# Attention sums of a graph network: which engine copies the next part's rows out of PSUM

## The chip, the cores and the metric

One core of one Trainium2 chip runs the kernel. The metric is the device time in microseconds (us) of one execution; lower is better.

## The reference, cut to what matters

The reference runs four graph layers over 3125 nodes of 128 features and 100000 edges. The second layer is a graph attention network with two attention layers in it, and only these two are touched:

```python
def gat_layer(x, W, att_src, att_dst, bias, src, dst, n):
    H, C = att_src.shape                                   # 4 heads of 32
    h = (x @ W).reshape(n, H, C)
    a_src = jnp.einsum('nhc,hc->nh', h, att_src)
    a_dst = jnp.einsum('nhc,hc->nh', h, att_dst)
    e = jax.nn.leaky_relu(a_src[src] + a_dst[dst], NEG_SLOPE)
    m = jax.ops.segment_max(e, dst, num_segments=n)
    ex = jnp.exp(e - m[dst])
    denom = jax.ops.segment_sum(ex, dst, num_segments=n)
    alpha = ex / denom[dst]
    out = jax.ops.segment_sum(alpha[:, :, None] * h[src], dst, num_segments=n)
    return out.reshape(n, H * C) + bias
```

## The kernel before, in words

The kernel treats attention densely: a table in DRAM holds for each source tile (25 tiles of 128 nodes) and each destination how many edges join the two, and `gat_sums` (line 1579) computes the sums over all sources with TensorE. It is called at the end of each of the two attention layers (line 1573).

Its work is cut into four parts (line 1581), each one half of the destinations (1568 columns, `HALF`) by one group of two heads. A part runs over the 25 source tiles. One tile of one part with its two heads is a *pair* `j`, so there are 100 pairs in a layer. The four engines go through the pairs in loops written out by hand, one loop an engine, tied by semaphores. In this text the steps of a pair have letters:

- **R** (`raise_half`, line 1686): ScalarE writes relu(0.8 (flat row + source score)) of the second head for half of the columns (784) to PSUM banks 4 and 5.
- **A** (`add_low`, line 1896): TensorE adds the row `low_row` on top of it, two bf16 matmuls.
- **E** (`exp_raised`, line 1695): ScalarE takes the exponential of that into SBUF.
- **K** (`exp_peak`, line 1704): ScalarE takes the exponential of the first head's half, in place.
- **W** (`weigh`, line 1768): VectorE multiplies by the edge counts, one instruction a head, 1568 columns each, so two a pair.
- **peak** (line 1763): VectorE makes the first head's argument of pair j + 2, 1568 columns.
- **S** (`sum_half`, line 1910): TensorE sums over the tile's sources, four f32 matmuls a half of the columns.
- A DMA from SyncE's queue (line 1633) loads the counts of each pair into one of two buffers.

ScalarE's order in pair j is E(j, 0), R(j, 1), K(j, 0), E(j, 1), R(j + 1, 0), K(j, 1). TensorE's is A(j, 1), S(j - 1, 0), A(j + 1, 0), S(j - 1, 1). VectorE's is W, W, peak(j + 2); its first W waits for K(j, 1).

Before a part starts, three rows of 1568 columns have to stand in all 128 partitions (`flat` twice and `steep`, double buffered by part). They are made in twelve *lifts* of 392 columns (`LIFTS = 12`, line 1585): TensorE's `lift` (lines 1855 to 1863) writes one lift into PSUM bank 6 or 7 in turn, and `lay` (lines 1645 to 1652) copies it to SBUF. Lifts 0 to 7 are two f32 matmuls each (a spread score and a subtraction), lifts 8 to 11 are one. Lift r waits until the copy of lift r - 2 has left its bank. For part 0 all twelve are done ahead of the first pair. For parts 1 to 3 they are done during the part before, two a pair: TensorE makes them at the end of its tiles t = 15 to 20, and ScalarE copies them at the end of its tiles t = 16 to 21, behind K(j, 1):

```python
if 16 <= t < 22:
    lay(i + 1, 2 * (t - 16))
    lay(i + 1, 2 * (t - 16) + 1)
```

This makes three *hand-overs* a layer, six in all, of twelve copies each, and two starts of twelve copies each: 96 copies. The semaphore `laid` that the copies raise is waited for by TensorE's lifts, by `turn_low` and `cross` (which use the same two banks), by VectorE's `turn` (line 1754) and its first peak of a part, and by ScalarE's first R of a part (line 1683).

Of the kernel before, what the change touches and what calls it, by code (L numbers as in the profile page):

```python
# [9 lines left out]
ACT = mybir.ActivationFunctionType  # L10
# [5 lines left out]
NT = -(-N_NODES // P)  # L16
# [1296 lines left out]
PIECE = HALF // 4  # L1313
# [265 lines left out]
def gat_sums(nc, m, hw, a_src, b_row, top, att_rep, hwT, low_parts):  # L1579

    parts = [(h, g) for h in range(2) for g in range(2)]
    last_pair = NT * len(parts)
    pieces = [slice(q * PIECE, (q + 1) * PIECE) for q in range(4)]
    ROUNDS = [range(0, 8), range(8, BLOCKS)]
    LIFTS = 12
    VB, EB = 4, 6
    acc, acc2, h_ = (r.rearrange("p t f -> p (t f)") for r in (m.acc[:, :, :], m.acc2[:, :, :], m.h[:, :, :]))
    with phase(nc) as (sb, ps, sem, block_):
        steep, flat = sb("steep", [P, 2, HALF]), sb("flat", [P, 2, 2, HALF])
# [11 lines left out]
        psum = ps("sums", [P, 8, 512])  # L1601
# [3 lines left out]
        made, peaked, raised, added, exped_d, exped_v, weighed, used = (  # L1605
            sem(n) for n in ("made", "peaked", "raised", "added", "exped_d", "exped_v", "weighed", "used"))
        diag_made, lifted, laid, low_turned, rowed = (sem(n) for n in ("diag_made", "lifted", "laid", "low_turned", "rowed"))
# [13 lines left out]
        def of_pair(j):  # L1621

            i, t = j // NT, j % NT
            h, g = parts[i]
            return i, h, g, t
# [9 lines left out]
        @block.scalar  # L1635
        def _(act):
            def copy_rows(j, r):

                act.wait_ge(low_turned, 2 * j + r + 1)
                if j >= 2:  # L1640
                    act.wait_ge(added, 2 * NT * (j - 1))
                cols = slice(ROUNDS[r][0] * P, (ROUNDS[r][-1] + 1) * P)
                nc.scalar.activation(low_row[:, j % 2, cols], side[0:3, 0:len(ROUNDS[r]) * P], ACT.Copy).then_inc(rowed, 1)

            def lay(j, r):

                act.wait_ge(lifted, LIFTS * j + r + 1)
                if j >= 2 and r == 0:
                    act.wait_ge(peaked, NT * (j - 1))
                    act.wait_ge(raised, 2 * NT * (j - 1))  # L1650
                into = (flat[:, j % 2, 0, :], steep[:, j % 2, :], flat[:, j % 2, 1, :])[r // 4][:, pieces[r % 4]]
                nc.scalar.activation(into, psum[:, EB + r % 2, 0:PIECE], ACT.Copy).then_inc(laid, 1)

            def keep(i):

                act.wait_ge(used, NT * (i + 1))
                for q in range(4):
                    nc.scalar.activation(saved[:, pieces[q]], psum[:, q, 0:PIECE], ACT.Copy).then_inc(kept, 1)

            def bend(i):  # L1660

                act.wait_ge(biased, i + 1)
                nc.scalar.activation(body, y, ACT.Relu)
                nc.scalar.activation(tail, y, ACT.Relu, scale=-1.0).then_inc(split, 1)

            def shrink(i):

                act.wait_ge(split, 2 * i + 1)
                nc.scalar.activation(tail, tail, ACT.Exp, scale=-1.0).then_inc(split, 1)

            def put_back(i, r):

                h, g = parts[i]
                act.wait_ge(back, 2 * i + r + 1)
                rows = slice(g * 2 * HC, (g + 1) * 2 * HC)
                c0, c1 = ROUNDS[r][0] * P, min((ROUNDS[r][-1] + 1) * P, HALF)
                nc.scalar.activation(m.hT[rows, h * HALF + c0:h * HALF + c1], side[0:2 * HC, 0:c1 - c0], ACT.Copy).then_inc(put, 1)

            def raise_half(j, s):

                i, h, g, t = of_pair(j)
                if t == 0 and s == 0:
                    act.wait_ge(laid, LIFTS * (i + 1))
                if j or s:
                    act.wait_ge(exped_v, 2 * j + s)
                nc.scalar.activation(slot, flat[:, i % 2, 1, halves[s]].rearrange("p (q n) -> p q n", q=2), ACT.Relu,  # L1686
                                     bias=a_src[:, 0, t, 2 * g + 1:2 * g + 2], scale=0.8).then_inc(raised, 1)

            def exp_raised(j, s):

                i, h, g, t = of_pair(j)
                act.wait_ge(added, 2 * j + s + 1)
                if j >= 2 and s == 0:
                    act.wait_ge(weighed, 2 * j - 2)
                nc.scalar.activation(z[(2 * j + 1) % 4][:, halves[s]].rearrange("p (q n) -> p q n", q=2), slot, ACT.Exp,
                                     bias=a_src[:, 1, t, 2 * g + 1:2 * g + 2]).then_inc(exped_v, 1)

            def exp_peak(j, s):

                i, h, g, t = of_pair(j)  # L1700
                if s == 0:
                    act.wait_ge(peaked, j + 1)
                into = z[2 * j % 4][:, halves[s]]
                nc.scalar.activation(into, into, ACT.Exp, bias=a_src[:, 1, t, 2 * g:2 * g + 1]).then_inc(exped_d, 1)  # L1704

            copy_rows(0, 0)
            copy_rows(0, 1)
            for r in range(LIFTS):
                lay(0, r)
            raise_half(0, 0)  # L1710
            for j in range(last_pair):
                i, h, g, t = of_pair(j)
                exp_raised(j, 0)
                raise_half(j, 1)
                exp_peak(j, 0)
                exp_raised(j, 1)
                if j + 1 < last_pair:
                    raise_half(j + 1, 0)
                exp_peak(j, 1)
                if i:  # L1720
                    if t == 0:
                        keep(i - 1)
                    if t == 6:
                        bend(i - 1)
                    if t == 7:
                        shrink(i - 1)
                    if t == 10:
                        put_back(i - 1, 0)
                    if t == 12:
                        put_back(i - 1, 1)  # L1730
                if i + 1 < len(parts):
                    if t in (14, 15):
                        copy_rows(i + 1, t - 14)
                    if 16 <= t < 22:
                        lay(i + 1, 2 * (t - 16))
                        lay(i + 1, 2 * (t - 16) + 1)
            i = len(parts) - 1
            keep(i)
            bend(i)
            shrink(i)  # L1740
            put_back(i, 0)
            put_back(i, 1)

        @block.vector
        def _(dve):
            v = nc.vector

            def turn(j):

                h, g = parts[j]  # L1750
                tiles = slice(h * HALF // P, h * HALF // P + BLOCKS)
                if j:
                    dve.wait_ge(laid, LIFTS * j)
                v.tensor_tensor(diag[:, :, :], mid(m.ident[:, :], BLOCKS), bc(top[:, tiles, 2 * g], P), ALU.mult).then_inc(diag_made, 1)

            def peak(j):

                i, h, g, t = of_pair(j)
                if t == 0:
                    dve.wait_ge(laid, LIFTS * (i + 1))  # L1760
                if j >= 2:
                    dve.wait_ge(weighed, 2 * j - 3)
                v.scalar_tensor_tensor(z[2 * j % 4], steep[:, i % 2, :], a_src[:, 0, t, 2 * g:2 * g + 1], flat[:, i % 2, 0, :], ALU.add, ALU.max).then_inc(peaked, 1)

            def weigh(n):

# [28 lines left out]
            v.memset(ones_b[:, :], 1.0)  # L1795
            v.tensor_copy(ident_b[:, :], m.ident[:, :]).then_inc(made, 1)
            turn(0)
            peak(0)
            peak(1)
            for j in range(last_pair):  # L1800
                i, h, g, t = of_pair(j)
                dve.wait_ge(count_in[j % 2], 16 * (j // 2 + 1))
                dve.wait_ge(exped_d, 2 * (j + 1))
                if j >= 2:
                    dve.wait_ge(used, j - 1)
                weigh(2 * j)
                dve.wait_ge(exped_v, 2 * (j + 1))
                weigh(2 * j + 1)
                if j + 2 < last_pair:
                    peak(j + 2)  # L1810
                if i:
                    if t == 3:
                        divide(i - 1, 0)
                        scale(i - 1, 0)
                    if t == 5:
                        divide(i - 1, 1)
                        scale(i - 1, 1)
                        shift(i - 1)
                    if t == 8:
                        curve(i - 1)  # L1820
                if i + 1 < len(parts) and t == 12:
                    turn(i + 1)
            i = len(parts) - 1
            divide(i, 0)
            scale(i, 0)
# [341 lines left out]
```

## Time and profile before

| | us |
|---|---|
| median of three runs | 6437.29 (6426.81 to 6446.16) |
| the profiled execution | 6435.7 |
| its span, first to last instruction | 6434.4 |

| engine | busy us | share of the span |
|---|---|---|
| TensorE, matmuls (PE) | 4688.7 | 73% |
| VectorE (DVE) | 3878.8 | 60% |
| ScalarE (ACT) | 2106.9 | 33% |
| GpSimd (POOL) | 2058.3 | 32% |

The shares are means over stages with different limits. The two stretches of attention sums lie from about 2967 to 3680 us and from about 4048 to 4740 us of the span. In them GpSimd is idle.

### The profile page before, as it was taken

How to read it: one execution, taken by the hardware profiler on the slowest of the kernel's cores; microseconds unless marked ns; L12 is line 12 of the kernel's file. 1: busy time of each engine (PE TensorE's matmuls, PEld its weight loads, DVE VectorE, ACT ScalarE, POOL GpSimd, SP SyncE). 2: the span in 40 equal slices, each digit the busy share in tenths (PEclk: the TensorE clock that was granted, in tenths of full speed). 3: DMA queues.
4: the chain of work that ended last, by engine and by line, in shares of the span. 5: the costliest groups of instructions: out<-in, count | busy, mean ns of one | idle time of the engine just before them, and what ended most of it. 6: DMA issues, size and time to landing. Idle time of an engine off the chain costs nothing. (4 is left out here: it accounts for less than half of the span.)

```text
span 6434.4 us, 69569 instructions
## 1 busy us (share of the span) xinstructions
PE 4688.7 (73%) x19532; PEld 2845.4 (44%) x19532; DVE 3878.8 (60%) x4559; ACT 2106.9 (33%) x3252; POOL 2058.3 (32%) x1810
## 2 busy tenths in 40 slices
PE   2788885554777778998888899788778877444443
PEld 1255553333566654895222299222234433333333
DVE  6699995767655556887787699788850020111112
ACT  0100344440003551445888610688840003000000
POOL 0677777300666640000000000000000003777776
PEclk7599998885889889555788655688979988555555
DMA  3111444437002356553333366233346646222222
GB/s 60 14 19 36 99 120 112 113 113 288 1 17 58 91 164 212 145 162 107 115 120 117 103 202 172 85 123 119 123 152 253 249 174 180 52 53 53 53 53 56
DMA packets 634292, 730.46 MB, mean 114 GB/s; under 512 B 106363, under 2 KB 566425, under 8 KB 614727
## 3 DMA queue, kind: packets, MB, share of 16 engines
q1 hardware_dynamic: 411814, 588.06, 29.2%
q10 hardware_dynamic: 170000, 81.96, 4.4%
q0 software_dynamic: 52144, 56.00, 3.8%
q8 instruction: 208, 3.41, 0.3%
q14 instruction: 126, 1.03, 0.1%
HBM read 542.42 MB, written 183.38 MB: 113 GB/s over the span
## 5 line engine op out<-in xcount | busy, mean ns | idle before, releaser
L1211 POOL DMA_INDIRECT ring<-rel_dram,rel_pair x806 | 765.9, 950 | 3281.8 <-POOLq L68 3036.4
L786 PE MATMUL total<-to,from 128*128 128x256 f32 x2816 | 777.0, 416 | 247.6 <-DVE to L678 140.5
L1291 PE MATMUL total<-ring,onehot 128*128 128x128 f32 x1612 | 415.5, 439 | 583.8 <-DMA ring<-rel_dram,rel_pair 583.0
L523 POOL DMA_INDIRECT cells_dram<-rec,place x742 | 715.2, 964 | 226.1 <-issue 210.3
L786 PEld LDWEIGHTS total<-to,from 128*128 128x128 f32 x2816 | 521.0, 200 | 508.8 <-issue 450.7
L1009 PE MATMUL total<-to,from 128*128 128x128 f32 x2816 | 599.8, 351 | 162.4 <-issue 146.5
L927 POOL TENSOR_TENSOR to<-to,acc 128x1024 f32<-128x1024 f32 x176 | 494.5, 2810 | 661.7 <-DVE to L973 661.7
L1246 DVE TENSOR_SCALAR onehot<-iota,loc_pair 128x128 f32<-128x128 f32 x806 | 182.6, 290 | 812.5 <-PE total L1291 812.5
L1291 PEld LDWEIGHTS total<-ring,onehot 128*128 128x128 f32 x1612 | 357.2, 326 | 641.9 <-issue 641.8
L1009 PEld LDWEIGHTS total<-to,from 128*128 128x128 f32 x2816 | 469.0, 222 | 293.6 <-issue 270.2
L737 ACT ACTIVATE stage<-total 128x512 f32<-128x512 f32 x313 | 186.7, 596 | 796.6 <-PE total L786 746.9
L1910 PE MATMUL sums<-acc,hw 128*64 128x392 f32 x1600 | 405.7, 640 | 48.4 <-DVE acc L1768 48.4
L1768 DVE SCALAR_TENSOR_TENSOR acc<-h,count 128x1568 f32<-128x1568 f32 x200 | 349.3, 1788 | 150.7 <-ACT h L1704 79.7
L973 DVE TENSOR_TENSOR to<-iota,acc 128x1024 f32<-128x1024 f32 x176 | 237.5, 1349 | 318.3 <-PE total L1009 314.8
L1910 PE MATMUL sums<-p,hw 128*64 128x392 f32 x1600 | 393.9, 624 | 39.1 <-DVE p L1768 38.9
L1768 DVE SCALAR_TENSOR_TENSOR p<-acc,count 128x1568 f32<-128x1568 f32 x200 | 349.3, 1788 | 115.8 <-issue 68.5
L1997 PE MATMUL total<-strip,xl 128*128 128x512 f32 (+1 forms) x1050 | 403.6, 547 | 1.6 <-ACT xl L2004 1.6
L1563 DVE CUSTOM_DVE_ANT_0 acc<-row,mask 128x3136 f32<-128x3136 f32 x100 | 342.0, 3420 | 67.7 <-ACT mask L1493 58.8
L1686 ACT ACTIVATE sums<-flat,a_src 128x784 f32<-128x784 f32 x400 | 367.2, 918 | 13.4
L1563 DVE CUSTOM_DVE_ANT_0 dump<-row,mask 128x3136 f32<-128x3136 f32 x100 | 341.9, 3419 | 5.4 <-ACT mask L1493 4.1
L1896 PE MATMUL sums<-low_row,ones_b 3*128 3x392 bf16 x800 | 246.1, 395 | 134.9 <-ACT sums L1686 133.5
L1235 ACT ACTIVATE acc<-acc 128x512 f32<-128x512 f32 (+1 forms) x7 | 4.1, 584 | 1005.7 <-DVE acc L1259 1005.7
(372 smaller groups left out, 6971.3 us busy)
## 6 DMA issues: line engine op xcount, KB each, us to landing
strip<-ac_dram SPq DMA_DIRECT2D x100, 1600.0 KB, 6.6
count<-ac_dram SPq DMA_DIRECT2D x200, 784.0 KB, 4.2
ac_dram<-stage ACTq DMA_DIRECT2D x625, 128.0 KB
lo_row<-lo_dram SPq DMA_DIRECT2D x44, 1024.0 KB, 6.9
h<-ac_dram SPq DMA_DIRECT2D x26, 1600.0 KB, 8.2
ac_dram<-stage SPq DMA_DIRECT2D x625, 64.0 KB, 1.6
acc<-ac_dram SPq DMA_DIRECT2D x24, 1600.0 KB, 8.2
rel_dram<-rows SPq DMA_DIRECT2D x25, 1024.0 KB, 5.4
```

Source lines behind the costliest of these rows:

```text
L523: pool.indirect_dma_start(m.cells_dram[:, :], bass.IndirectOffsetOnAxis(ap=m.place[:, j:j + 1], axis=0), m.rec[:, j, :], None).then_inc(mo ...
L786: nc.tensor.matmul(total[:, at(spot, FULL)], from_[:, n % RING, u, :], to[:, n % RING, u, :, :].rearrange("p k d -> p (k d)"), start=False ...
L927: nc.gpsimd.tensor_tensor(to[:, b, :, 1, :], to[:, b, :, 0, :], bc(m.share_col[:, cols], P), ALU.mult).then_inc(weighed, 1)
L1009: nc.tensor.matmul(spots[:, at(spot), 0:P].rearrange("p o n -> p (o n)"), from_[:, n % RING, u, :], to[:, n % RING, u, 1, :], start=False, ...
L1211: pool.indirect_dma_start(ring[:, j % SLOTS, :], None, m.rel_dram[:, :], bass.IndirectOffsetOnAxis(ap=m.rel_pair[:, j:j + 1], axis=0)).the ...
L1291: last = nc.tensor.matmul(total[:, at(col, D)], onehot[:, j % U, :], ring[:, j % SLOTS, :], start=False, stop=False, skip_group_check=True)
L1563: v.tensor_tensor_reduce(dump[i % 2][:, 0:2 * HALF], row[:, k, 0:2 * HALF], mask[T % MASKS][:, 0:2 * HALF], 1.0, -BIG, ALU.add, ALU.max, t ...
L1686: nc.scalar.activation(slot, flat[:, i % 2, 1, halves[s]].rearrange("p (q n) -> p q n", q=2), ACT.Relu, bias=a_src[:, 0, t, 2 * g + 1:2 * ...
L1768: v.scalar_tensor_tensor(p[n % 4], z[n % 4], FLOOR, count[:, j % 2, :], ALU.min, ALU.mult).then_inc(weighed, 1)
L1896: last = nc.tensor.matmul(psum[:, VB + q, 0:PIECE], ones_b[:, :], low_row[:, i % 2, at0 + q * PIECE:at0 + (q + 1) * PIECE], start=False, s ...
L1910: last = nc.tensor.matmul(psum[kk * 2 * HC:(kk + 1) * 2 * HC, q, 0:PIECE], hw[:, t, 2 * g + kk, :], p[(2 * j + kk) % 4][:, piece], start=t ...
L1997: last = nc.tensor.matmul(total[:, cols], xl[:, t, :], into[:, cols], start=t == 0, stop=t == NT - 1)
```

## The change

The function `lay` moves from ScalarE's program to VectorE's, with the same waits, and the copy becomes VectorE's `tensor_copy` instead of ScalarE's `activation(..., Copy)`. For part 0 VectorE copies behind `turn(0)` and ahead of `peak(0)`. For later parts it copies two lifts behind peak(j + 2) at its tiles t = 15 to 20, where ScalarE did so at its tiles 16 to 21. `copy_rows` stays on ScalarE, and nothing changes on TensorE and SyncE.

```diff
@@ scalar
-            def lay(j, r):
-
-                act.wait_ge(lifted, LIFTS * j + r + 1)
-                if j >= 2 and r == 0:
-                    act.wait_ge(peaked, NT * (j - 1))
-                    act.wait_ge(raised, 2 * NT * (j - 1))
-                into = (flat[:, j % 2, 0, :], steep[:, j % 2, :], flat[:, j % 2, 1, :])[r // 4][:, pieces[r % 4]]
-                nc.scalar.activation(into, psum[:, EB + r % 2, 0:PIECE], ACT.Copy).then_inc(laid, 1)
...
             copy_rows(0, 0)
             copy_rows(0, 1)
-            for r in range(LIFTS):
-                lay(0, r)
             raise_half(0, 0)
...
                     if t in (14, 15):
                         copy_rows(i + 1, t - 14)
-                    if 16 <= t < 22:
-                        lay(i + 1, 2 * (t - 16))
-                        lay(i + 1, 2 * (t - 16) + 1)
@@ vector
+            def lay(j, r):
+
+                dve.wait_ge(lifted, LIFTS * j + r + 1)
+                if j >= 2 and r == 0:
+                    dve.wait_ge(peaked, NT * (j - 1))
+                    dve.wait_ge(raised, 2 * NT * (j - 1))
+                into = (flat[:, j % 2, 0, :], steep[:, j % 2, :], flat[:, j % 2, 1, :])[r // 4][:, pieces[r % 4]]
+                v.tensor_copy(into, psum[:, EB + r % 2, 0:PIECE]).then_inc(laid, 1)
...
             turn(0)
+            for r in range(LIFTS):
+                lay(0, r)
             peak(0)
...
-                if i + 1 < len(parts) and t == 12:
-                    turn(i + 1)
+                if i + 1 < len(parts):
+                    if t == 12:
+                        turn(i + 1)
+                    if 15 <= t < 21:
+                        lay(i + 1, 2 * (t - 15))
+                        lay(i + 1, 2 * (t - 15) + 1)
```

## Rows read from the trace of the kernel before

**Rows 1.** The page: busy us of an engine, share of the span, instructions.

```profile
PE 4688.7 (73%) x19532; PEld 2845.4 (44%) x19532; DVE 3878.8 (60%) x4559; ACT 2106.9 (33%) x3252; POOL 2058.3 (32%) x1810
```

**Rows 2.** Windows: stretch, length, busy PE, PEld, DVE, ACT, POOL, clock, DMA share, GB/s.

```profile
2986.20:3674.50 688.30, 580.36 (x2237) 176.57 (x2237) 540.40 (x321) 565.94 (x673) 0.00 (x0) 0.78 0.36 115
4067.60:4735.50 667.90, 552.16 (x2237) 169.79 (x2237) 540.39 (x321) 564.74 (x673) 0.00 (x0) 0.82 0.37 118
```

**Rows 3.** Timeline of ScalarE, a pair at the low clock: start, us, engine, line.

```profile
3074.29 0.92 ACT L1695 ACTIVATE acc<-sums,a_src 128x784 f32<-128x784 f32 x1 [1.06 <-PE sums L1896]
...
3081.44 0.92 ACT L1695 ACTIVATE h<-sums,a_src 128x784 f32<-128x784 f32 x1 [0.84 <-PE sums L1896]
```

**Rows 4.** Timeline of all engines, full clock: pairs 18 and 19.

```profile
3118.93 0.93 PE L1860 MATMUL sums<-hwT,att_rep 128*128 128x392 f32 x2
...
3121.76 0.50 PE L1896 MATMUL sums<-low_row,ones_b 3*128 3x392 bf16 x2
3122.19 1.54 PE L1910 MATMUL sums<-acc,hw 128*64 128x392 f32 x8
3122.30 0.91 ACT L1695 ACTIVATE acc<-sums,a_src 128x784 f32<-128x784 f32 x1 [1.07 <-PE sums L1896]
...
3123.24 0.92 ACT L1686 ACTIVATE sums<-flat,a_src 128x784 f32<-128x784 f32 x1
3124.10 0.93 ACT L1704 ACTIVATE acc<-acc,a_src 128x784 f32<-128x784 f32 x1
3124.22 0.50 PE L1896 MATMUL sums<-low_row,ones_b 3*128 3x392 bf16 x2 [0.49 <-ACT sums L1686]
...
3124.94 0.86 ACT L1652 ACTIVATE steep<-sums 128x392 f32<-128x392 f32 x2
3125.12 3.49 DVE L1768 SCALAR_TENSOR_TENSOR p<-acc,count 128x1568 f32<-128x1568 f32 x2 [1.93 <-issue]
...
3125.69 0.91 ACT L1695 ACTIVATE h<-sums,a_src 128x784 f32<-128x784 f32 x1
3126.11 1.58 PE L1863 MATMUL sums<-hwT,att_rep 128*128 128x392 f32 x4
...
3127.63 0.50 PE L1896 MATMUL sums<-low_row,ones_b 3*128 3x392 bf16 x2
3128.67 1.54 PE L1910 MATMUL sums<-p,hw 128*64 128x392 f32 x8 [0.54 <-DVE p L1768]
```

**Rows 5.** Timeline of VectorE at the second hand-over, full clock.

```profile
3303.68 3.50 DVE L1768 SCALAR_TENSOR_TENSOR p<-acc,count 128x1568 f32<-128x1568 f32 x2 [0.76 <-issue]
3307.09 1.85 DVE L1763 SCALAR_TENSOR_TENSOR acc<-steep,a_src,flat 128x1568 f32<-128x1568 f32 x1
...
3315.70 3.50 DVE L1768 SCALAR_TENSOR_TENSOR p<-acc,count 128x1568 f32<-128x1568 f32 x2 [0.76 <-issue]
...
3320.94 3.49 DVE L1768 SCALAR_TENSOR_TENSOR acc<-h,count 128x1568 f32<-128x1568 f32 x2
...
3326.77 3.49 DVE L1768 SCALAR_TENSOR_TENSOR p<-acc,count 128x1568 f32<-128x1568 f32 x2 [0.57 <-issue]
```

**Rows 6.** Instructions of line 1652 (the copies): ns min/median/max, first and last start, forms.

```profile
L1652 ACT ACTIVATE flat<-sums x64: 473/483/498, 2972.9 to 4555.6; 128x392 f32<-128x392 f32 x64
```

**Rows 7.** Groups by form: copies of VectorE out of PSUM; busy us, mean ns.

```profile
L667 DVE COPY acc<-tp 128x256 f32<-128x256 f32 x11 | 4.7, 424 | 1.6
L1299 DVE COPY top<-alike 128x1408 f32<-128x1408 f32 x1 | 1.6, 1625 | 5.2 <-PE alike L836 5.2
L1780 DVE TENSOR_TENSOR both<-sums,share 128x512 f32<-128x512 f32 x4 | 2.8, 692 | 0.1
```

**Rows 8.** Timeline at the first start: the last copies and the first peak.

```profile
2983.26 0.50 ACT L1652 ACTIVATE flat<-sums 128x392 f32<-128x392 f32 x1 [0.16 <-PE sums L1863]
...
2984.78 0.50 ACT L1652 ACTIVATE flat<-sums 128x392 f32<-128x392 f32 x1 [0.16 <-PE sums L1863]
...
2986.16 1.85 DVE L1763 SCALAR_TENSOR_TENSOR h<-steep,a_src,flat 128x1568 f32<-128x1568 f32 x1 [18.14 <-ACT flat L1652]
```

## The prediction

> **What bounds the kernel now.** I read the page's busy times first. TensorE is the busiest engine with 4688.7 us, VectorE follows with 3878.8 us and ScalarE has 2106.9 us [rows 1]. That says nothing of the place of the change, so I went to the windows of the attention sums. The hundred pairs of the first layer take 688.3 us, those of the second 667.9 us, with the same instructions. In both, ScalarE (566 and 565 us) and VectorE (540 us) are busy for some 80% of the time and TensorE for 83 to 84%, so no engine is the bound alone [rows 2]. The granted clock differs: a mean of 0.78 and 0.82 of the full 2.4 GHz, thus a mixture of its two levels. The timelines show what bounds at each level. At 1.2 GHz TensorE's order bounds: a pair takes 3081.44 - 3074.29 = 7.15 us, and ScalarE waits for TensorE's A twice in it [rows 3]. At 2.4 GHz with no lifts the W of neighbouring pairs are 5.24 and 5.83 us apart, 5.54 on average [rows 5]. That alternation is a loop of two pairs through three engines, whose links stand in rows 4: W to S 3.55, S to the next A 1.46, A to E 0.54, E to R 0.94, R to K 0.86, K to E 0.84, E to R 0.94, R to K 0.86, K to W 1.02, in sum 11.01 us, against 11.07 of the two gaps. (K to E without copies between is K to the copies, 3124.10 to 3124.94.)
>
> At a hand-over there are two regimes. While lifts 0 to 7 are made (four pairs) the loop is A(j, 1) to E 0.54, E to R 0.94, R to A 0.98, A to S 0.43, S to the lifts 1.46, two lifts 2.83 (3118.93 to 3121.76): 7.18 us a pair [rows 4]. Neither copy engine is in that loop. While lifts 8 to 11 are made and the last two copied, W starts are 6.01 us apart (3303.68 to 3315.70 for two) [rows 5]; there ScalarE has no idle time: its six steps of a pair (5.28, twice 0.94 + 0.86 + 0.84) and the two copies, which hold it for 0.75 us (3124.94 to 3125.69) [rows 4], make 6.03.
>
> **What the change takes from ScalarE.** 96 copies of 483 ns (the median of the 64 into `flat`) [rows 6]: 24 at the two starts, 72 at the six hand-overs, in 36 couples of 0.75 us. In the four pairs with a period of 7.19 us, ScalarE waits 1.07 us for A right behind [rows 4], so 24 couples were hidden and go for nothing. In the other twelve couples ScalarE was the bound, and what is late next decides.
>
> **What it adds to VectorE.** No copy of 392 columns of f32 from PSUM stands in the trace on VectorE. The nearest are 256 columns with 424 ns and 1408 with 1625 ns [rows 7]: the slope is 1201 / 1152 = 1.04 ns a column, so 392 columns cost 424 + 136 x 1.04 = 566 ns. The ends are 424 ns and the 692 ns of a product of 512 columns with a PSUM operand [rows 7]. I take 566, since 392 is nearest to 256 and the two copies are of the same kind. Back to back neighbours overlap by 0.08 us (two W of 1.79 stand as 3.49), so a couple costs 1.05 us, 0.77 and 1.30 at the ends.
>
> The Trainium skill speaks against the change here: Advanced Engine Details and Errata, section TRN2 Errata, says that ScalarE lies closer to PSUM and VectorE closer to SBUF, to be used accordingly. Its page VectorE: DVE Perf Modes, section on the TRN2 errata, has (120 + 392) / 0.96 = 533 ns for this copy and (172 + 392) / 1.2 = 470 ns on ScalarE; the trace has 483 for the latter [rows 6]. By 533 ns a couple would be 0.07 us shorter than in my sum, and the sum would be the same to 0.2 us a hand-over.
>
> **Pairs with lifts 0 to 7.** VectorE idles 1.93 us ahead of W(19) [rows 4]. Its program reaches the copies 3.41 + 1.77 = 5.18 us after W starts (W and peak less the overlaps), and two copies end at 6.23, ahead of the next W at 7.19. Does it wait for `lifted` there? The lifts end at 3121.76 [rows 4], peak(20) at 3123.11 (5.18 behind W(18), which is 7.19 ahead of W(19)): they are done. Behind the copies only the next W is queued. The lifts that wait for `laid` come 7 us apart, and their banks are free 1.9 us ahead (W(18) + 6.23 = 3124.16, the lifts at 3126.11). Cost 0. If the cover were gone, two copies would cost up to 1.05 us a pair.
>
> At the low clock A(j + 1, 1) comes behind the lifts in TensorE's order, and the next W needs E, R and K behind that A: 0.54 + 0.94 + 0.86 + 1.02 = 3.36 us for a couple of 1.05. Cost 0 as well.
>
> **The pairs after that**, worked out with the links above for the first hand-over at full clock. Two lifts of one matmul each I take at half of 2.83, 1.42.
> W(19) stays at 3125.12. E(20, 0) no longer waits for copies: 3124.94 in place of 3125.69. A(20, 1) comes 0.43 + 1.46 + 1.42 behind 3124.22: 3127.53 (before 3127.63). R(21, 0) is at 3129.01. S(19, 0) starts at 3128.67 as before, and A(21, 0) at 3130.13 (before 3130.23, a period of 6.01 behind 3124.22). K(20, 1) would allow W(20) at 3130.89, but VectorE is free at 3125.12 + 6.23 = 3131.35. W(21) again: 3137.58. For W(22) VectorE has no copies ahead: it is free at 3142.76, and K(22, 1), 0.8 us earlier than before, allows it. Then the loop of 11.01 us holds: W(23) is 3137.58 + 11.01 = 3148.59 and W(24) 3142.76 + 11.01 = 3153.77, or 3153.85 with VectorE free only then.
> Before, by the gaps of rows 5 laid on W(19): 3131.13, 3137.14, 3143.15, 3148.39, 3154.22. The difference is +0.22, +0.44, -0.39, +0.20, -0.37 us. So the change gives W(22) and W(24) some 0.4 us, takes 0.2 to 0.4 from W(21) and W(23), and the part ends on W(24). Where the clock falls before the part ends, TensorE's order counts instead, and A(22, 0) is late: S(20, 0) at 3131.35 + 3.55 and A 1.46 later, 3136.36, against 3136.24 before (two periods of 6.01 behind 3124.22): +0.1. I take three hand-overs of each kind, 3 x (-0.37) + 3 x 0.1 = -0.8 us. With 0.77 us a couple all six come out near -0.8 each, -5 in sum; with 1.30 us near +0.6, +4.
>
> **The starts.** Copies 8 to 11 alternate with the lifts, 1.52 us for two (2983.26 to 2984.78), and the last releases peak(0) [rows 8]. A copy longer by 566 - 483 = 83 ns is paid about three times: +0.25 us a layer, +0.5 in all (-0.2 to +1.3 for the ends). Copies 0 to 7 there hide under two lifts' matmuls.
>
> **Moved instructions.** The copies issue no DMA, and no queue of SyncE or GpSimd is passed. `turn`, the first peak and ScalarE's first R of a part still find `laid` raised three tiles earlier.
>
> **The sum.** -0.8 + 0.5 = -0.3 us on the profiled 6435.7, 6435.4; the median of the runs stands 1.6 us above that execution, so I forecast 6437.0.
>
> **Rivals.**
> *Relief of ScalarE.* If ScalarE's time were on the path in all 36 couples, 36 x 0.75 = 27 us would go: 6410. For it: ScalarE is the busiest but TensorE in rows 2. Against it: the 1.07 us wait [rows 4] in two thirds of the pairs. Chance 0.03.
> *The slower and farther engine.* If VectorE, late by 0.44 us at the end of the hand-over, never gave it back and each copy's extra 83 ns were paid, 6 x 0.44 + 96 x 0.08 = 10.5 us: 6447. It decides from the point where W(24), not a lead in ScalarE, ends the part. That is the skill's rule on PSUM again. Chance 0.07, still within 0.3%.
> *The clock falls earlier, slower than before.* VectorE's late W(20) and W(21) let TensorE idle longer ahead of S(20, 0): it could start at about 3133.9 and waits until 3134.9, 1.0 us against 0.6 before. If that idle time, or the mere shift of the pattern, lets the grant fall to 1.2 GHz sooner behind each hand-over, every pair so caught costs 7.15 - 5.54 = 1.6 us. It decides from two more low pairs a hand-over: 6 x 2 x 1.6 = 19 us, 6456. What speaks for it: equal work took 20.4 us more in the layer with the lower mean clock [rows 2]. Against it: TensorE idled 0.54 us or more in every such pair before and the clock held. Chance 0.08.
> *The pattern turns out kinder,* with ScalarE's lead in W(22): the same price the other way, 6418. Chance 0.05.
> *The copies don't move, or nothing comes of it:* a copy on VectorE is certain from the program; that it changes nothing is my forecast.
>
> **How the numbers follow.** The forecast has 0.77, the others 0.03, 0.07, 0.08 and 0.05. 0.3% is 19 us, about what a measurement of this kernel tells from no change (three runs lie within 19.4 us). Faster 0.07 (relief, and most of the kinder pattern), slower 0.08, the same 0.85. The range has the ends of the copy's cost (-5 to +5), the scatter of the runs about their median (-10 to +9) and part of the clock cases: 6423 to 6452.
>
> **What would show it.** Right: copies of VectorE near 566 ns; 7.19 us a pair with lifts 0 to 7 unchanged, its idle ahead of W cut from 1.93 to about 0.95 us; gaps of 6.2 us between W(19), W(20) and W(21), then about 5.2; ScalarE waiting for A in the pairs that had none; the same number of low pairs within the two layers' difference. Wrong: a pair with lifts 0 to 7 over 7.3 us; a clock mean of a layer outside 0.76 to 0.84; a copy under 424 or over 692 ns; a start over 1 us longer.

## The result, and the profile after

The changed kernel takes 6462.98 us (median of 17 runs, 6449.15 to 6472.53), beside 6443.67 us for the kernel before (17 runs, 6426.81 to 6460.61). The ratio is 1.0028 with a 95% interval of 1.0019 to 1.0037: 18 us slower. The prediction said no change, 6437.0 us with a range of 6423 to 6452, and was wrong. The profiled execution took 6463.7 us, 28.0 more than that of before, so it overstates the typical loss by some 10 us.

The page's busy times and the windows of each layer's hundred pairs, changed kernel (columns as in [rows 1] and [rows 2]; the windows run from the first peak to the last copy out of the sums, as there):

```profile
PE 4748.2 (73%) x19532; PEld 2863.2 (44%) x19532; DVE 3922.6 (61%) x4655; ACT 2071.6 (32%) x3156; POOL 2061.7 (32%) x1810
...
2984.30:3675.40 691.10, 585.56 (x2237) 176.50 (x2237) 556.75 (x357) 553.89 (x637) 0.00 (x0) 0.77 0.36 114
4068.60:4764.30 695.70, 594.84 (x2237) 178.66 (x2237) 557.08 (x358) 552.84 (x636) 0.00 (x0) 0.75 0.35 114
```

All of the loss lies here: 691.1 + 695.7 = 1386.8 us against 688.3 + 667.9 = 1356.2 [rows 2], 30.6 us more. TensorE's matmul count is the same (2237 recorded in each layer of each), yet its busy time grew by 1180.4 - 1132.5 = 47.9 us. Beside the longer busy time stands a lower granted clock: 0.77 and 0.75 in place of 0.78 and 0.82. With two levels, full and half, the time at 1.2 GHz is 2 x (1 - clock) of the length: 303 + 240 = 543 us before, 318 + 348 = 666 us after, 123 more. A pair costs 7.15 us at that level and 5.54 at the other (the prediction's numbers), so each microsecond there loses 1 - 5.54 / 7.15 = 0.225: 123 x 0.225 = 27.7 of the 30.6 us. That is an estimate: it takes all of the added time to lie in pairs without lifts, as a pair with lifts 0 to 7 takes 7.2 us at either level.

The windows from W(19) to W(30) around the six hand-overs, first the kernel before:

```profile
3125.12:3201.32 76.20, 63.48 (x245) 19.09 (x243) 58.57 (x35) 61.93 (x77) 0.00 (x0) 0.75 0.35 114
3297.67:3368.55 70.88, 55.54 (x245) 17.66 (x243) 58.56 (x35) 61.58 (x77) 0.00 (x0) 0.88 0.38 122
3468.69:3539.32 70.63, 55.70 (x245) 17.67 (x243) 58.56 (x35) 61.58 (x77) 0.00 (x0) 0.88 0.39 122
4208.02:4276.49 68.47, 53.59 (x240) 16.58 (x237) 58.50 (x36) 61.73 (x76) 0.00 (x0) 0.90 0.37 120
4374.28:4443.69 69.41, 56.56 (x240) 17.13 (x237) 58.51 (x36) 61.95 (x76) 0.00 (x0) 0.85 0.37 118
4543.38:4611.96 68.58, 51.24 (x245) 16.54 (x243) 58.55 (x36) 61.47 (x77) 0.00 (x0) 0.95 0.40 129
```

and the same pairs of the changed kernel:

```profile
3122.65:3195.23 72.58, 57.90 (x240) 17.36 (x237) 60.13 (x40) 59.83 (x70) 0.00 (x0) 0.81 0.35 113
3293.42:3369.72 76.30, 63.31 (x245) 19.12 (x243) 60.20 (x39) 59.90 (x71) 0.00 (x0) 0.75 0.36 113
3466.02:3539.46 73.44, 59.41 (x237) 18.08 (x235) 60.12 (x39) 59.83 (x70) 0.00 (x0) 0.78 0.36 112
4208.87:4283.65 74.78, 60.74 (x237) 18.40 (x235) 60.11 (x39) 59.82 (x70) 0.00 (x0) 0.76 0.35 109
4382.40:4458.64 76.24, 63.24 (x245) 19.08 (x243) 60.20 (x40) 59.92 (x71) 0.00 (x0) 0.75 0.35 113
4554.88:4628.33 73.45, 59.42 (x237) 18.09 (x235) 60.13 (x40) 59.82 (x70) 0.00 (x0) 0.78 0.36 112
```

The six sum to 424.2 us before and 446.8 after: 22.6 of the 30.6 us. A further 11.5 us stand in a stretch of the second layer's last part, which has no hand-over, between its W(5) and its W(19):

```profile
4611.96:4695.86 83.90, 63.01 (x292) 18.86 (x289) 76.03 (x46) 76.94 (x89) 0.00 (x0) 0.91 0.42 135
4628.33:4723.73 95.40, 84.24 (x297) 22.95 (x293) 76.15 (x48) 78.15 (x89) 0.00 (x0) 0.68 0.37 119
```

The first line is the kernel before. In every other profile of this case without added matmuls in that stretch, and in the first layer of this one, it takes 94.7 to 96.3 us. So most of what the two profiles differ by beyond 18 us is a lucky profile of before and no effect of the change.

In the six hand-overs the clock column goes from a mixture (0.75 to 0.95, only the first at 0.75) to 0.75 to 0.81 everywhere, while VectorE's busy time grew by 1.6 us a window and ScalarE's shrank by 1.9.

What the copies did by themselves is in VectorE's timeline at the second hand-over of the changed kernel (L1763 is W, L1749 peak, L1758 the copies):

```profile
3293.42 3.49 DVE L1763 SCALAR_TENSOR_TENSOR acc<-h,count 128x1568 f32<-128x1568 f32 x2 [0.98 <-issue]
3296.83 1.85 DVE L1749 SCALAR_TENSOR_TENSOR h<-steep,a_src,flat 128x1568 f32<-128x1568 f32 x1
3298.59 1.03 DVE L1758 COPY flat<-sums 128x392 f32<-128x392 f32 x2
3299.54 3.48 DVE L1763 SCALAR_TENSOR_TENSOR p<-acc,count 128x1568 f32<-128x1568 f32 x2
3302.94 1.84 DVE L1749 SCALAR_TENSOR_TENSOR acc<-steep,a_src,flat 128x1568 f32<-128x1568 f32 x1
3304.71 1.03 DVE L1758 COPY flat<-sums 128x392 f32<-128x392 f32 x2
3305.66 3.48 DVE L1763 SCALAR_TENSOR_TENSOR acc<-h,count 128x1568 f32<-128x1568 f32 x2
...
3310.82 3.48 DVE L1763 SCALAR_TENSOR_TENSOR p<-acc,count 128x1568 f32<-128x1568 f32 x2
...
3318.25 3.50 DVE L1763 SCALAR_TENSOR_TENSOR acc<-h,count 128x1568 f32<-128x1568 f32 x2 [2.19 <-ACT h L1695]
```

W(19) to W(22) stand 6.12, 6.12 and 5.16 us apart (before 6.01 each, [rows 5]), and a couple of copies takes 1.03 us. That is near what was computed. But then W(23) comes 7.43 us behind W(22), where before it came 5.24 behind. TensorE's waits show what lies between. The kernel before, second hand-over, the starts of S(., 0) that waited for VectorE (L1910), and the A ahead of S(21, 0), which waited for ScalarE (L1896):

```profile
3301.22 1.54 PE L1910 MATMUL sums<-acc,hw 128*64 128x392 f32 x8 [0.54 <-DVE acc L1768]
3307.23 1.54 PE L1910 MATMUL sums<-p,hw 128*64 128x392 f32 x8 [0.54 <-DVE p L1768]
3312.18 0.50 PE L1896 MATMUL sums<-low_row,ones_b 3*128 3x392 bf16 x2 [1.42 <-ACT sums L1686]
3313.24 1.54 PE L1910 MATMUL sums<-acc,hw 128*64 128x392 f32 x8 [0.56 <-DVE acc L1768]
3319.25 1.54 PE L1910 MATMUL sums<-p,hw 128*64 128x392 f32 x8 [1.33 <-DVE p L1768]
```

The changed kernel (L1897 is A, L1911 S):

```profile
3296.97 1.54 PE L1911 MATMUL sums<-acc,hw 128*64 128x392 f32 x8 [0.54 <-DVE acc L1763]
3303.08 1.54 PE L1911 MATMUL sums<-p,hw 128*64 128x392 f32 x8 [0.73 <-DVE p L1763]
3307.01 0.50 PE L1897 MATMUL sums<-low_row,ones_b 3*128 3x392 bf16 x2 [0.49 <-ACT sums L1677]
3309.19 2.82 PE L1911 MATMUL sums<-acc,hw 128*64 128x392 f32 x8 [1.68 <-DVE acc L1763]
3311.94 0.83 PE L1897 MATMUL sums<-low_row,ones_b 3*128 3x392 bf16 x2
```

Counted from W(19), TensorE does the A ahead of S(21, 0) 13.59 us behind, in place of 14.51 before: ScalarE, free of its copies, lets it go 0.92 us sooner. W(21) is 0.21 us later, and S(21, 0) 15.77 us behind W(19) in place of 15.57. So S(21, 0) waits 1.68 us in place of 0.56, while A waits 0.49 in place of 1.42. The two waits together are 2.17 us against 1.98: TensorE idles hardly more, but in one longer piece. S(21, 0) then takes 2.82 us in place of 1.54 and the next A 0.83 in place of 0.50. The granted clock was 1.00 from W(19) to 3309.19 and 0.50 from 3309.40 to 3312.70.

The same wait stands in all six hand-overs of the changed kernel, and in the third and the sixth the clock outlived it. The third:

```profile
3481.79 1.54 PE L1911 MATMUL sums<-p,hw 128*64 128x392 f32 x8 [1.68 <-DVE p L1763]
```

There the granted clock was 1.00 from W(19) to 3493.50, and 0.50 from 3493.70 to 3524.00. So the longer wait alone doesn't settle the fall. What holds in all six is that the clock has fallen by 28 us behind W(19), before W(24) ends the part. In the kernel before it did so in the first, fourth and fifth; in the others it was still 1.00 at W(24).

### The profile page after: what moved, and what is told of

Read it like the earlier page. It is cut to its first block and busy times, and to the rows that moved or that the text cites. A ratio compares the mean times of both kernels' runs of the same rounds, so it can differ in the third digit from the quotient of the medians.

```text
span 6462.4 us, 69569 instructions
## 1 busy us (share of the span) xinstructions
PE 4748.2 (73%) x19532; PEld 2863.2 (44%) x19532; DVE 3922.6 (61%) x4655; ACT 2071.6 (32%) x3156; POOL 2061.7 (32%) x1810
## 3 DMA queue, kind: packets, MB, share of 16 engines
q14 instruction: 126, 1.03, 0.1%
## 5 line engine op out<-in xcount | busy, mean ns | idle before, releaser
L1911 PE MATMUL sums<-p,hw 128*64 128x392 f32 x1600 | 420.5, 660 | 42.1 <-DVE p L1763 41.9
L1911 PE MATMUL sums<-acc,hw 128*64 128x392 f32 x1600 | 421.8, 663 | 35.3 <-DVE acc L1763 34.9
L1763 DVE SCALAR_TENSOR_TENSOR acc<-h,count 128x1568 f32<-128x1568 f32 x200 | 349.2, 1787 | 140.6 <-ACT h L1695 99.0
L1763 DVE SCALAR_TENSOR_TENSOR p<-acc,count 128x1568 f32<-128x1568 f32 x200 | 349.2, 1787 | 123.6 <-ACT acc L1695 84.9
L1897 PE MATMUL sums<-low_row,ones_b 3*128 3x392 bf16 x800 | 255.0, 407 | 127.6 <-ACT sums L1677 127.0
L692 DVE TENSOR_REDUCE top<-alike 128x4 f32<-128x512 f32 x352 | 236.4, 685 | 148.2 <-PE alike L802 146.1
```

Of the source, the lines that this page charges most:

```text
L1763: v.scalar_tensor_tensor(p[n % 4], z[n % 4], FLOOR, count[:, j % 2, :], ALU.min, ALU.mult).then_inc(weighed, 1)
L1897: last = nc.tensor.matmul(psum[:, VB + q, 0:PIECE], ones_b[:, :], low_row[:, i % 2, at0 + q * PIECE:at0 + (q + 1) * PIECE], start=False, s ...
L1911: last = nc.tensor.matmul(psum[kk * 2 * HC:(kk + 1) * 2 * HC, q, 0:PIECE], hw[:, t, 2 * g + kk, :], p[(2 * j + kk) % 4][:, piece], start=t ...
```

## Experiments

All ratios are to the kernel before, on the same chip. The windows and gaps are each from one profiled execution. Theory A: the change costs through TensorE's clock, since the first pairs without lifts come sooner and with longer waits. Theory B: the copies' own time on VectorE costs.

**Where in the hand-over.** VectorE copies lifts 0 to 7, ScalarE again 8 to 11 (`lay_act` is `lay` on ScalarE, with one more wait: for the copy ahead of it):

```diff
 scalar:
+                    if 20 <= t < 22:
+                        lay_act(i + 1, 2 * (t - 16))
+                        lay_act(i + 1, 2 * (t - 16) + 1)
 vector:
-                    if 15 <= t < 21:
+                    if 15 <= t < 19:
```

> VectorE copies lifts 0 to 7 (and all of the starts), ScalarE copies lifts 8 to 11 at the end of its tiles 20 and 21, as before. Theory A (the clock falls earlier because of the pairs from 19 on, where W(20) and W(21) are late and pair 21 has lost ScalarE's copies): the gaps of W from pair 19 are 6.0, 6.0, 6.0, 5.2, 5.8 again as before, the clock is full at the part's end in about half of the hand-overs, and the time is that of before, ratio 0.998 to 1.001. Rival B (what costs is VectorE's having copies at all, anywhere in the hand-over, or the start): the time stays that of the changed kernel, ratio 1.002 to 1.004.

Measured: 1.0009 (0.9998 to 1.0019). The gaps are 5.9, 6.2, 6.2, then 5.2 and 5.8 where the clock held (three of six, as expected), not quite those expected. By the means two thirds of the loss are gone, with eight of twelve copies still on VectorE. Rival B's 1.002 to 1.004 for "anywhere in the hand-over" lies just outside the interval; that the rest is exactly zero is not shown. In this profile the A ahead of S(21, 0) waits 1.63 us, and the clock held in three hand-overs behind it.

The converse, lifts 0 to 7 on ScalarE (`16 <= t < 20`) and 8 to 11 on VectorE (`19 <= t < 21`), which here also waits for ScalarE's copies ahead of its own:

> The converse: ScalarE copies lifts 0 to 7 at its tiles 16 to 19 as before, VectorE copies lifts 8 to 11 at its tiles 19 and 20 (and all of the starts). Theory A: gaps of W from pair 19 are 6.1, 6.1, 5.2, 5.8, 5.3, low clock at the part's end in most hand-overs, and the ratio to before is that of the change, 1.002 to 1.004. Rival B by the eight early copies: ratio 0.999 to 1.001.

Measured: 1.0034 (1.0021 to 1.0048). Gaps 6.3, 6.3, 5.2; TensorE's wait ahead of S(21, 0) is 1.88 us in its profile, or 2.23 in one hand-over. By the means, four copies a hand-over carry the whole loss; the added wait has a part in these gaps.

**Which engine's share.** The changed kernel, with ScalarE loaded as before by copies that nobody reads:

```diff
+                    if 16 <= t < 22:
+                        for k in range(2):
+                            nc.scalar.activation(both[:, (2 * t + k) % 4 * PIECE:((2 * t + k) % 4 + 1) * PIECE], flat[:, i % 2, 1, pieces[0]], ACT.Copy)
```

> The changed kernel, and ScalarE makes two more copies of 392 columns (of data that nobody reads) where it had the real ones, at its tiles 16 to 21. If the loss comes from ScalarE's being free (pair 21 runs 5.2 instead of 6.0 us and TensorE then idles sooner), the gaps return to about 6.1, 6.1, 6.0 and the time to that of before, ratio 0.999 to 1.001. If it comes from VectorE's copies making W late, the ratio stays 1.002 to 1.004. If both engines' load costs directly, it is over 1.004.

Measured: 0.9999 (0.9986 to 1.0012). This is the sharpest run: the changed kernel with work added and none taken away, and the loss is gone. Its windows from W(19) to W(30):

```profile
3111.82:3187.20 75.38, 60.49 (x245) 18.49 (x243) 60.26 (x39) 61.86 (x77) 0.00 (x0) 0.80 0.35 115
3283.60:3354.50 70.90, 55.72 (x245) 17.63 (x243) 60.26 (x39) 61.77 (x77) 0.00 (x0) 0.88 0.39 121
3450.85:3521.80 70.95, 55.77 (x245) 17.68 (x243) 60.27 (x40) 61.83 (x77) 0.00 (x0) 0.88 0.39 122
4189.59:4265.90 76.31, 63.60 (x245) 19.10 (x243) 60.30 (x40) 62.15 (x77) 0.00 (x0) 0.75 0.35 114
4362.21:4433.10 70.89, 55.71 (x245) 17.63 (x243) 60.27 (x39) 61.77 (x77) 0.00 (x0) 0.88 0.38 121
4529.46:4600.40 70.94, 55.74 (x245) 17.67 (x243) 60.27 (x39) 61.82 (x77) 0.00 (x0) 0.88 0.39 123
```

VectorE is as busy as in the changed kernel (60.3 us), but four of the six are back at 70.9 us and a clock of 0.88. The gaps are 6.12, 6.11, 6.01, and TensorE's two waits ahead of S(21, 0) are close to those of before again (1.42 and 0.56):

```profile
3298.32 0.50 PE L1900 MATMUL sums<-low_row,ones_b 3*128 3x392 bf16 x2 [1.49 <-ACT sums L1677]
3299.37 1.54 PE L1914 MATMUL sums<-acc,hw 128*64 128x392 f32 x8 [0.55 <-DVE acc L1766]
```

TensorE idles 1.49 + 0.55 = 2.04 us there, against 2.17 in the changed kernel. The sums hardly differ; what differs is how the waits lie, and that the pairs without lifts begin 0.85 us later. These runs don't part the two. VectorE's copies alone (theory B) cost nothing that these runs can tell.

The same, loaded at tile 21 only (`if t == 21:`):

> The changed kernel, and ScalarE makes two more copies (of data that nobody reads) at the end of tile 21 only. Theory A in its sharper form (it is the couple of copies gone from ScalarE at tile 21, the only one with no lifts behind it, that starts the lift-free pairs one pair sooner and brings TensorE's idle time forward): gaps of W 6.1, 6.1, 6.0, 5.2, 5.8, 5.2 and the time of before, ratio 0.999 to 1.001, although five of ScalarE's six couples stay gone. Rival (all of ScalarE's relief matters): the ratio stays at 1.002 to 1.003.

Measured: 1.0006 (0.9988 to 1.0023), not decisive. The time fits, but its wide interval nearly reaches the loss, and the profiled execution is not like that of before: the third gap is 5.64 us, not 6.0, and five of its six windows from W(19) to W(30) last over 71 us (70.8 to 76.4). The edit hit its target only in part, and whether the couple at tile 21 alone is the cause stays open.

**The starts.** VectorE copies at the two starts only:

> VectorE copies at the two starts only, ScalarE at all hand-overs, as before. By the prediction's term of the starts, 0.5 us in all: ratio 0.999 to 1.001. If the start shifted the clock's pattern for the whole part by itself, up to the change's 1.003.

Measured: 1.0012 (1.0000 to 1.0025). More than the 0.5 us expected, but the run with ScalarE loaded has the same starts and 0.9999, and in the profile of the changed kernel the first start takes 13.19 us from first copy to first peak (2971.14 to 2984.33), 13.26 before (2972.9 in [rows 6] to 2986.16 in [rows 8]). The second layer's start is about 0.1 us longer. A cost of the starts is not shown.

The profiles of these runs bear theory A out together. From the first to the last W of both layers, the three with a ratio near 1 and that of before take 1326.0 to 1344.3 us, with layer clocks of 0.77 to 0.83; the changed kernel and the one with lifts 8 to 11 on VectorE take 1356.3 and 1366.8 us, with 0.74 to 0.77. The run loaded at tile 21 only stands between in its ratio but not in its profile (1357.3 us, 0.75 and 0.77).

**Holding the clock.** If idle time of TensorE lets the clock fall, small matmuls in its waits should hold it. They write columns 392 to 511 of banks 0 to 3, which hold nothing:

```diff
+            def fill(n):
+                for k in range(n):
+                    nc.tensor.matmul(psum[:, k % 4, PIECE:512], ident_b[:, :], ident_b[:, 0:512 - PIECE], start=False, stop=True, skip_group_check=True)
                 add_low(j, 1)
+                if t >= 21:
+                    fill(6)
...
                     sum_half(j - 1, 1)
+                if t >= 21:
+                    fill(6)
```

> The changed kernel with twelve small bf16 matmuls of 120 columns a pair on TensorE in tiles 21 to 24 of every part (columns 392 to 511 of banks 0 to 3, that nobody reads), six behind A(j, 1) and six behind S(j - 1, 1), where TensorE waits. Theory A (idle time of TensorE there lets the clock fall): the clock stays full to the part's end, the gap across the part change goes from 10.7 to about 8.8 us, and 15 to 30 us go, ratio to before 0.997 to 1.000. Rival (the fall is not due to TensorE's idle time): the clock falls as before and the added matmuls cost 8 x 4 pairs x about 0.7 us = 22 us more, ratio about 1.006.

Measured: 0.9986 (0.9975 to 0.9997). With the same edit in the kernel before:

> The kernel before with the same twelve small matmuls a pair in tiles 21 to 24. Theory A says that the change costs through the clock alone: with the clock held over these pairs this kernel and the changed kernel with the same matmuls (ratio 0.9986) come out alike, within 0.15%: ratio 0.997 to 1.000. If the moved copies cost directly as well, this one is faster than that by more, ratio under 0.997.

Measured: 0.9981 (0.9971 to 0.9990). With the clock held in these pairs the two kernels lie 0.05% apart, inside both intervals, instead of 0.28%. In the changed kernel's profile five of six hand-overs now have a clock of 1.00 from W(19) to W(24), where none had before; in the kernel before with the same matmuls all six have, in place of three.

The same matmuls in all pairs without lifts (`2 <= t < 14 or t >= 21`), in the changed kernel and in the one before, and there with three in place of the first six:

> The changed kernel with six and six small matmuls a pair in tiles 2 to 13 and 21 to 24, so also in the pairs without lifts. Theory A: the clock stays full nearly throughout the sums, pairs come to about 5.5 to 6 us in place of a mean of 6.7, and 16 pairs x 8 parts x about 1 us = 100 us or more go: ratio 0.98 to 0.99. Rival (TensorE's idle time between pairs is not what lets the clock fall): low pairs grow by 0.7 to 1.3 us each, ratio over 1.005.

> The kernel before with the same matmuls as the run just above. Theory A: same clock, ratio 0.98 to 0.99, and within 0.2% of the changed kernel with them: whichever engine copies no longer matters once the clock is held.

> The kernel before with three in place of six matmuls behind A(j, 1), six behind S(j - 1, 1). If nine a pair hold the clock as well, it is up to 3 x 0.05 us a pair faster than with twelve, ratio 0.98 to 0.99; if they do not, more low pairs return and the ratio lies nearer to 1, 0.99 to 1.0.

Measured: 0.9920 (0.9906 to 0.9933), 0.9901 (0.9885 to 0.9918) and 0.9924 (0.9911 to 0.9938). The direction is right and the size was too large: 49 to 64 us, not 100. The first two don't confirm that the kernels are alike: the changed one is 0.19% behind, within the 0.2% expected but not far from the loss of 0.28%, with five and four runs and intervals that overlap. Nine matmuls a pair gave 0.9924, which the intervals don't part from twelve. Behind each part change the clock still fell. So 30 more matmuls went there, into banks 6 and 7, where TensorE waits for ScalarE to empty the others (3.52 us at the second hand-over of the kernel before), and six in the next pair:

```diff
+                    if t == 0:
+                        pe.wait_ge(laid, LIFTS * (i + 1))
+                        fill_side(30)
+                    if t == 1:
+                        fill_side(6)
```

> The kernel before with the twelve small matmuls a pair in tiles 2 to 13 and 21 to 24, and 30 more at the part change behind S(24, 1), where TensorE waits some 3.5 us for ScalarE to empty the banks, with six more in the next pair (into banks 6 and 7, free there). If that wait is what lets the clock fall behind each part change, 6 x 2 to 5 us go beyond the 0.9901 of the kernel without them: ratio 0.985 to 0.989. If not, 0.990 to 0.992.

> The same matmuls in the changed kernel. With the clock held the place of the copies costs only what the links of the loop say, under 0.1%: within 0.2% of the run just above.

Measured: 0.9894 (0.9875 to 0.9913) and 0.9894 (0.9876 to 0.9912). The step beyond 0.9901 is smaller than expected and inside the intervals, so what the 36 matmuls add is not shown. The two kernels have the same ratio, as expected, though with four and five runs the intervals are nearly 0.4% wide, and this pair alone would hardly show a loss of 0.28%. Both beat the kernel before by some 68 us, with medians of 6363.7 and 6367.3 us. Three of the six windows from W(19) to W(30) of the changed kernel so filled:

```profile
3270.32:3335.70 65.38, 55.21 (x366) 22.14 (x363) 60.12 (x39) 59.48 (x70) 0.00 (x0) 1.00 0.39 126
3431.54:3496.90 65.36, 55.18 (x366) 22.16 (x363) 60.11 (x39) 59.50 (x70) 0.00 (x0) 1.00 0.39 126
4314.85:4380.25 65.40, 55.22 (x367) 22.15 (x363) 60.14 (x40) 59.50 (x70) 0.00 (x0) 1.00 0.39 126
```

The clock is 1.00 throughout, and the same eleven pairs take 65.4 us in place of 72.6 to 76.3, with some 120 more matmuls in them. A fourth window is like these; in the first and fourth hand-overs the clock still fell early (0.88, 71.1 and 71.8 us).

## Why the prediction was wrong, by its steps

- **The copy's price** was right: 557 ns measured (median of 64) for 566, a couple 1.03 for 1.05 us. The 533 ns that it worked out beside them by the Trainium skill (VectorE: DVE Perf Modes, section on the TRN2 errata) are 24 ns short of it; the measurement decides.
- **Pairs with lifts 0 to 7** were right: W(18) to W(19) is 7.2 us in the changed kernel too, and VectorE's idle time ahead of W(19) fell from 1.93 to 0.98 us, as the two copies fill it.
- **The pairs after** were right up to W(22): 6.23, 6.23 and 5.18 us computed, 6.12, 6.12 and 5.16 measured. Where the clock held to W(24), in the third and the sixth hand-over, W(23) and W(24) followed at 5.82 and 5.30 us, for 5.83 and 5.18 computed.
- **The failing step** is the next one: "I take three hand-overs of each kind". It carried the clock of the kernel before over to the changed one, as though the grant didn't depend on how TensorE's work lies. The term came out at -0.8 us for six hand-overs; measured in the two profiles it is +22.6. The run with only the starts moved has the hand-overs of before, and its six windows sum to 431.4 us; against that the term is +15.4. In every one of the six the clock fell before the part's end, not in three.
- **Its rival was on the page.** "The clock falls earlier" priced 19 us and 6456 us; the ratio gives 18 us. Its direction and its kind were right; that the size fits so well is in part luck, as the two low pairs a hand-over were assumed and not derived. It had a chance of 0.08. Three things were misjudged. The prediction named only the wait ahead of S(20, 0), 1.0 us computed and 0.73 measured. Its own times gave the next one: W(21) at 3137.58, so S(21, 0) at 3137.58 + 3.55 = 3141.13, while TensorE is through with S(20, 1) at 3136.36 + 0.43 + 1.46 = 3138.25 and has but one A to do in between. The longest new wait ahead of an S (1.68 us) was never written down. And the reason against, that TensorE idled 0.54 us or more in every such pair and the clock held, was not so: in the trace of before the clock fell ahead of W(24) in three of the six hand-overs. A clock that falls in half of the cases is one that a small shift may tip.
- **The rule on PSUM** (the Trainium skill, Advanced Engine Details and Errata, TRN2 Errata: ScalarE for PSUM, VectorE for SBUF) would have given the right side, but not by its mechanism. The trace agrees with it: VectorE's copies are 74 ns longer than ScalarE's (557 against 483). But the run that keeps them there and loads ScalarE too is as fast as before.
- **The clock** is what decided. Both kernels go back and forth between the levels, and between W(19) and the falls ahead of W(24) no wait of TensorE in the two profiles is over 1.7 us. The Trainium skill's page TensorE: Matmul & The Clock Gate, section A second HAM failure mode: psum-queue depth-cycling, tells of a kernel in which short idle spells of TensorE between groups of matmuls came often enough to make the clock swing between its two levels. The trace agrees with that, with waits of 0.5 to 1.7 us. I had not weighed it.
- **Starts:** +0.5 us predicted; the first took 0.07 us less, the second about 0.1 us more.
- **What would show it:** the clock mean of the second layer, 0.75, lies outside the 0.76 to 0.84 that the prediction named as its refutation.

What stays open: what in the order of TensorE's work tips the clock. The kernel before and the run with the starts alone have early falls too in their profiles (three of six each), behind the same gaps of W as in others where it held. The change made them the rule rather than setting them off alone.

## What to carry to other kernels

Where a stretch is at one clock level bound by TensorE and at the other by a loop of engines, price an edit by what it does to TensorE's waits, wherever they lie, before its instruction times: the swing between the levels (1.6 us a pair here) is larger than any copy, and a granted clock that is a mixture is the sign to look. To relieve an engine that is not the bound can move and gather TensorE's waits; here the loss came with that and went when the engine was loaded again. Where its idle time can't be avoided, cheap matmuls into unused columns are worth a try: they gave 1.1% here, nearly four times what the change lost, with either engine copying.

## What the runs showed of the hardware that I had not expected

- Almost equal idle time of TensorE can get different clocks. With 1.42 + 0.56 us of waits around an A (kernel before) the clock was still 1.00 at W(24) in three of six hand-overs, with 1.49 + 0.55 us (ScalarE loaded) in four, with 0.49 + 1.68 us (changed kernel) in none. These are one profile each.
- Twelve bf16 matmuls of 120 columns a pair, 0.49 us for six at 2.4 GHz, changed the time at 1.2 GHz in the sums from 518 to 295 us between the first and the last W (kernel before, both layers: clocks of 0.78 and 0.83 over 673 and 653 us, then 0.89 and 0.88 over 640 and 641 us), and the time of the kernel by 1%.
